# Phi by scans in all four stages of a Runge-Kutta recurrence, with TensorE's first correction amid its tiles

**Profiler page.** The page is one execution under the profiler, slowest core; times in us unless marked ns, Lnnn a source line. Parts: engine busy times, 40 slices in busy tenths (PEclk is TensorE's granted clock), DMA queues, the critical chain, the costliest instruction groups (busy, mean ns, idle before and its releaser), DMA issues. The chain is left out here.

```text
span 1168.3 us, 79489 instructions; the slowest of 8 cores (1162.2 to 1168.3 us)
## 1 busy us (share of the span) xinstructions
PE 1054.9 (90%) x30021; PEld 938.7 (80%) x30021; DVE 1100.3 (94%) x11363; ACT 617.4 (53%) x4360; POOL 453.1 (39%) x2109
## 2 busy tenths in 40 slices
PE   7888888888888888899999989999998889899898
PEld 5888788878888888899999988999988886466676
DVE  6999999999999999999999999999999995599997
ACT  4555555555555555544444445554445442488753
POOL 2444444444444444444444444444444442011100
PEclk9999999999999999999999999999999999899999
DMA  4111111120000001000000000000000000392000
GB/s 115 32 41 41 41 41 41 41 58 20 22 23 21 22 23 41 4 6 5 5 5 5 5 5 4 5 6 5 6 4 5 5 4 3 97 334 77 1 2 19
DMA packets 10434, 36.25 MB, mean 31 GB/s; under 512 B 1984, under 2 KB 4416, under 8 KB 9280
## 3 DMA queue, kind: packets, MB, share of 16 engines
q1 hardware_dynamic: 9888, 31.03, 8.8%
q10 hardware_dynamic: 160, 0.13, 0.0%
HBM read 28.53 MB, written 0.52 MB: 25 GB/s over the span
## 5 line engine op out<-in xcount | busy, mean ns | idle before, releaser
L311 PEld LDWEIGHTS osc_state<-osc_Tl,osc_CW 128*128 128x128 f16 x14336 | 502.6, 96 | 136.5 <-issue 124.1
L311 PE MATMUL osc_state<-osc_Tl,osc_CW 128*128 128x48 f16 x14336 | 592.5, 183 | 1.3 <-issue 1.3
L482 ACT ACTIVATE osc_T<-osc_state 128x2 f32<-128x2 f32 x2046 | 332.7, 173 | 412.7 <-PE osc_state L295 390.0
L295 PE MATMUL osc_state<-osc_Tl,osc_CW 128*128 128x48 f16 x2048 | 367.0, 183 | 88.7 <-DVE osc_Tl L719 83.9
L340 PE MATMUL osc_main<-osc_Th,osc_CW 128*128 128x48 f16 x8192 | 327.2, 183 | 3.9 <-DVE osc_CW L575 3.7
L719 DVE TENSOR_TENSOR osc_Tl<-osc_T,osc_Th 128x2 f16<-128x2 f32 x2048 | 312.7, 158 | 2.0 <-ACT osc_T L482 1.9
L340 PEld LDWEIGHTS osc_main<-osc_Th,osc_CW 128*128 128x128 f16 x8192 | 262.4, 96 | 5.4 <-DVE osc_CW L575 4.2
L485 ACT ACTIVATE osc_square<-osc_state 128x2 f32<-128x2 f32 x1536 | 245.8, 168 | 0.0
L295 PE MATMUL osc_state<-osc_phi,osc_ID 128*128 128x2 f16 x1536 | 241.7, 164 | 1.2 <-DVE osc_phi L728 0.6
L724 DVE SCALAR_TENSOR_TENSOR osc_cube<-osc_square,osc_state 128x2 f32<-128x2 f32 x1536 | 226.9, 148 | 0.0
L315 PEld LDWEIGHTS <-osc_CW 128*128 128x128 f16 x2048 | 196.0, 96 | 1.1 <-issue 0.6
(11 more groups left out here) (223 smaller groups left out, 1821.2 us busy)
## 6 DMA issues: line engine op xcount, KB each, us to landing
stage<-w_up SPq DMA_DIRECT2D x16, 512.0 KB, 4.2
RU<-moe_up SPq DMA_DIRECT2D x4, 2048.0 KB, 18.8
stage_down<-w_down SPq DMA_DIRECT2D x16, 256.0 KB, 3.0
RD<-moe_down SPq DMA_DIRECT2D x1, 4096.0 KB, 38.8
RD<-coup SPq DMA_DIRECT2D x1, 1024.0 KB, 6.0
att_KR<-att_qkp SPq DMA_DIRECT2D x16, 64.0 KB, 2.6
att_QR<-att_qkp SPq DMA_DIRECT2D x14, 64.0 KB, 2.6
wst<-w_qkv SPq DMA_DIRECT2D x1, 768.0 KB, 6.4
```

The source lines that it names most:

```text
L295: return pe.add_instruction(mybir.InstMatmult(name=nc.get_next_instruction_name(), start_tensor_calc=False, stop_tensor_calc=False, tile_s ...
L311: pe.matmul(out, weights, x, start=False, stop=False, skip_group_check=True)
L482: act.activation(T[:, 1 + t % 2 if s == 0 else 0, half[h]], source(h), ACT.Tanh, scale=unit).then_inc(tanh_ready, 1)
```

**Starting point.**

| what | before |
|---|---|
| time, median of 3 runs (lowest, highest) | 1169.85 us (1169.7, 1187.69) |
| profiled execution: its own time | 1170.09 us |
| its span, slowest core (all cores) | 1168.3 us (1162.2 to 1168.3) |
| busy: TensorE matmul, its weight load | 1054.9 us (90%), 938.7 us (80%) |
| busy: VectorE | 1100.3 us (94%), 11363 instructions |
| busy: ScalarE, GpSimd | 617.4 us (53%), 453.1 us (39%) |
| window 100 to 200 us: busy PE, DVE, ACT, POOL | 86.09, 98.40, 56.82, 46.11 us |
| window 500 to 600 us: busy PE, DVE, ACT, POOL | 97.76, 97.82, 48.28, 45.23 us |
| granted clock of TensorE in both windows | 1.00 |

**Computes.**

```python
def _derivative(q, p, drive, coupling, bias):
    i_couple = jnp.tanh(q) @ coupling.T
    dq = q - q ** 3 / 3.0 - p + drive + i_couple + bias
    dp = EPSILON * (q + ALPHA - BETA * p)
    return (dq, dp)

def _rk4_step(q, p, drive, coupling, bias):
    dq1, dp1 = _derivative(q, p, drive, coupling, bias)
    dq2, dp2 = _derivative(q + 0.5 * DT * dq1, p + 0.5 * DT * dp1, drive, coupling, bias)
    dq3, dp3 = _derivative(q + 0.5 * DT * dq2, p + 0.5 * DT * dp2, drive, coupling, bias)
    dq4, dp4 = _derivative(q + DT * dq3, p + DT * dp3, drive, coupling, bias)
    q_next = q + DT / 6.0 * (dq1 + 2 * dq2 + 2 * dq3 + dq4)
    p_next = p + DT / 6.0 * (dp1 + 2 * dp2 + 2 * dp3 + dp4)
    return jnp.clip(q_next, -CLAMP, CLAMP), jnp.clip(p_next, -CLAMP, CLAMP)
...
x = x + ffn(recurrence(cond, cond, x, coupling, bias), W1, W2, W3)
x = x + experts(attention(x, mask, ...), ...)
```

**Modification.** Stages 1 to 3 evaluate phi as stage 0 does. ScalarE copies each half of the state three times, behind its tanh, in place of the square; VectorE makes phi by one scan for each half and the cube in fp32 by one scan over both halves; GpSimd makes the negative of the cube, which is the last term of the next stage's scan. Stage 0 makes its cube by a scan too, and ScalarE's square of q is gone. On TensorE, in stages 1 to 3, the correction of the first half stands behind four tiles and that of the second half ahead of the last tile; the signals come from the last tile of each half, which is two columns wide. The zero operand of filler matmuls is a broadcast.

```diff
-                first_tile(0, 0, 0)
-                for m, k in ((0, 1), (1, 0), (1, 1), (2, 0), (2, 1), (3, 0)):
+                for m, k in ((0, 1), (1, 0), (1, 1)):
                     tile(m, k)
-                first_tile(0, 2, 1)
...
+                if s:
+                    correct(0)
+                    for m, k in ((2, 0), (2, 1)):
                         tile(m, k)
-                    correct(h)
+                    first_tile(0, 2, 1)
+                    for m, k in ((0, 3), (1, 2)):
+                        tile(m, k)
+                    last_tile(1, 3)
+                    for m, k in ((3, 0), (3, 1), (2, 2), (2, 3), (3, 2)):
+                        tile(m, k)
+                    correct(1)
+                    last_tile(3, 3)
+                else:
...
-                def square_of(h):
-                    act.activation(square[:, half[h]], source(h), ACT.Square, scale=(FINE * unit ** 3 / 3) ** 0.5).then_inc(square_ready, 1)
+                def copy_of(h):
+                    act.activation(by_power(of_state[:, (s - 1) % 2])[:, half[h], 1:4],
+                                   source(h).unsqueeze(2).to_broadcast([P, 2, 3]), ACT.Copy).then_inc(copy_ready, 1)
...
+            def evaluate(t, s, h):
+                of = of_state[:, (s - 1) % 2] if s else of_now[:, t % 2]
+                dve.tensor_tensor_scan(horner[:, of_half[h]], of[:, of_half[h]], terms[:, s, of_half[h]],
+                                       0.0, ALU.mult, ALU.add).then_inc(phi_ready, 1)
+
+            def cubed(t, s):
+                of = of_state[:, (s - 1) % 2] if s else of_now[:, t % 2]
+                dve.tensor_tensor_scan(cubes[:, s % 2], of, no_term[:, s], 0.0, ALU.mult, ALU.add).then_inc(cube_ready, 1)
+
+            def deltas_and_phis(t, s):
+                for h in range(2):
+                    delta(t, s, h)
+                    dve.wait_ge(copy_ready, 2 * ((STAGES - 1) * t + s - 1) + h + 1)
+                    if h == 0:
+                        dve.wait_ge(terms_ready, STAGES * t + s)
+                    evaluate(t, s, h)
...
             def second_stage(t):
-                row, n = R[:, t % 2], [0, 0]
-                for h in range(2):
-                    delta(t, 1, h)
-                    n[h] = own.mark(cubed(t, 1, h, FINE))
-                own.wait(n[0])
-                change(cube[:, 1], cube[:, 0], 0)
+                row = R[:, t % 2]
+                deltas_and_phis(t, 1)
+                cubed(t, 1)
                 dve.wait_ge(r_ready, t + 1)
                 own.mark(from_state(row[:, 0], 1, -PULL[1], row[:, 0]))
-                own.wait(n[1])
-                change(cube[:, 1], cube[:, 0], 1)
...
-                pool.wait_ge(phi_ready, 2 * STAGES * t + 2)
+                pool.wait_ge(q_ready, t + 1)
                 n = own.mark(pool.tensor_tensor(row, q_of(t).unsqueeze(1).to_broadcast([P, 5, DC]), of_q[:], ALU.mult))
+                pool.wait_ge(cube_ready, STAGES * t + 1)
+                pool.tensor_scalar_mul(term_of(1), cube_of(0), -1.0).then_inc(terms_ready, 1)
...
+                pool.wait_ge(cube_ready, STAGES * t + 2)
+                pool.tensor_scalar_mul(term_of(2), cube_of(1), -1.0).then_inc(terms_ready, 1)
...
                 pool.wait_ge(guess_ready, t + 1)
-                pool.tensor_tensor(before[:], cube[:, 0], row[:, 3], ALU.subtract).then_inc(before_ready, 1)
+                pool.wait_ge(cube_ready, STAGES * t + 3)
+                pool.tensor_tensor(term_of(3), row[:, 3], cube_of(2), ALU.subtract).then_inc(terms_ready, 1)
```

More of the change, by code:

```diff
@@ L184, in oscillator @@
         ID = sb("ID", [P, P], F16)
-        zero = sb("zero", [P, 512], F16)
+        zero = sb("zero", [P, P], F16)
         condS, biasS, biasM = sb("condS", [P, DC]), sb("biasS", [P, DC]), sb("biasM", [P, DC])
         T, Th, Tl = sb("T", [P, 3, DC]), sb("Th", [P, 2, DC], F16), sb("Tl", [P, 2, DC], F16)
[L189 to L193, removed]
+        horner, cubes = sb("horner", [P, DC * 4], F16), sb("cubes", [P, 2, DC * 4])
+        of_now, of_state = sb("of_now", [P, 2, DC * 4]), sb("of_state", [P, 2, DC * 4])
+        terms, no_term = sb("terms", [P, STAGES, DC * 4]), sb("no_term", [P, STAGES, DC * 4])
         last_q = sb("last_q", [P, DC])
@@ L202, in oscillator @@
         part, late = sb("part", [P, DC]), sb("late", [P, DC])
-        base, before = sb("base", [P, DC]), sb("before", [P, DC])
+        base = sb("base", [P, DC])
         hadS = sb("hadS", [P, P])
@@ L210, in oscillator @@
         setup_act, setup_dve, setup_pe = sem("setup_act"), sem("setup_dve"), sem("setup_pe")
[L211 removed]
+        state_ready, tanh_ready, copy_ready = sem("state_ready"), sem("tanh_ready"), sem("copy_ready")
         delta_ready, phi_ready, seed_ready, th_ready = sem("delta_ready"), sem("phi_ready"), sem("seed_ready"), sem("th_ready")
         main_ready, nd_ready, drive_split = sem("main_ready"), sem("nd_ready"), sem("drive_split")
[L214 removed]
+        q_ready, m_ready = sem("q_ready"), sem("m_ready")
         guess_ready, cube_ready = sem("guess_ready"), sem("cube_ready")
[L216 removed]
+        terms_ready, w_ready, r_ready = sem("terms_ready"), sem("w_ready"), sem("r_ready")
         dve_own, pool_own = sem("dve_own"), sem("pool_own")
@@ L275, in q_of, with cube_of @@
         def q_of(t):
-            return by_power(factors[:, t % 2])[:, :, 1]
+            return by_power(of_now[:, t % 2])[:, :, 1]
+        def cube_of(s):
+            return by_power(cubes[:, s % 2])[:, :, 3]
         main_sums = main_ps[:, :].rearrange("p (m n) -> p m n", n=LANE)[:, :, 0]
@@ L317, in first_tile, with last_tile @@
                     held(out, weights, x)
+                def last_tile(m, k):
+                    out, weights, x = operands(m, k)
+                    pe.matmul(out[:, 0:2], weights, x[:, 0:2], start=False, stop=False, skip_group_check=True).then_inc(state_ready, 1)
                 def correct(h):
-                    change = phi if s else by_power(horner)[:, :, 3]
                     pe.ldweights(ID[:])
                     pe.wait_ge(phi_ready, 2 * g + h + 1)
-                    held(bank_half(par, h), ID[:], change[:, half[h]]).then_inc(state_ready, 1)
+                    return held(bank_half(par, h), ID[:], by_power(horner)[:, half[h], 3])
                 first_tile(0, 0, 0)
-                for m, k in ((0, 1), (1, 0), (1, 1), (2, 0), (2, 1), (3, 0)):
+                for m, k in ((0, 1), (1, 0), (1, 1)):
                     tile(m, k)
-                first_tile(0, 2, 1)
-                for h, rest in enumerate((((0, 3), (1, 2), (1, 3)),
-                                          ((3, 1), (2, 2), (2, 3), (3, 2), (3, 3)))):
-                    for m, k in rest:
+                if s:
+                    correct(0)
+                    for m, k in ((2, 0), (2, 1)):
                         tile(m, k)
-                    correct(h)
+                    first_tile(0, 2, 1)
[7 more added lines that the diff above has]
+                else:
+                    for m, k in ((2, 0), (2, 1), (3, 0)):
+                        tile(m, k)
+                    first_tile(0, 2, 1)
+                    for m, k in ((0, 3), (1, 2), (1, 3), (3, 1)):
+                        tile(m, k)
+                    correct(0).then_inc(state_ready, 1)
+                    for m, k in ((2, 2), (2, 3), (3, 2), (3, 3)):
+                        tile(m, k)
+                    correct(1).then_inc(state_ready, 1)
             def couple_main(t, first, last):
@@ L354, in keep_busy @@
                 for _ in range(times):
-                    pe.matmul(gu_ps[:, 0:width], zero[:, 0:P], zero[:, 0:width], start=True, stop=True, skip_group_check=True)
+                    pe.matmul(gu_ps[:, 0:width], zero[:], zero[:, 0:1].to_broadcast([P, width]), start=True, stop=True, skip_group_check=True)
             def kick():
-                pe.matmul(acc0[:, :], zero[:, 0:P], zero[:, :], start=True, stop=True)
+                pe.matmul(acc0[:, :], zero[:], zero[:, 0:1].to_broadcast([P, 512]), start=True, stop=True)
             def project(n, first, last):
@@ L432, in _ @@
             for b in range(4):
-                last = pe.matmul(state[:, b, :], zero[:, 0:P], zero[:], start=True, stop=True)
+                last = pe.matmul(state[:, b, :], zero[:], zero[:, 0:1].to_broadcast([P, 512]), start=True, stop=True)
             last.then_inc(setup_pe, 1)
@@ L491, in stage_of @@
                     if s:
[L492 to L496, removed]
+                        copy_of(h)
             act.wait_ge(setup_dve, 4)
@@ L587, in _ @@
             n = own.mark(dve.tensor_tensor(base[:], start_n[:], condS[:], ALU.mult))
-            dve.memset(factors[:], 0.0)
+            dve.memset(of_now[:], 0.0)
+            dve.memset(of_state[:], 0.0)
             own.wait(n)
             n = own.mark(dve.scalar_tensor_tensor(start_n[:], condS[:], -(DIFF + FINE), base[:], ALU.mult, ALU.add))
```

(79 more changed lines are left out.)

6 lines of the change are left out of this document (removed).

**Effect.** The kernel now needs 5.1% more time.

The changed kernel took 1229.55 us (median of 4 runs, 1228.25 to 1230.55) against 1169.78 us for the kernel before: 1.051 times its time, 95% interval 1.048 to 1.053. It is slower by 59.8 us. The profiled execution took 1229.59 us, with a span of 1227.7 us on its slowest core, core 6.

The account below looks back on a forecast made before the run. It took a serial loop of 256 steps of four stages, with VectorE barely keeping pace, as the bound; 3 x 0.035 + 0.02 - 0.03 = 0.095 us a step, about 24 us, gave 1145 us, range 1128 to 1170 us.

Parts of the forecast that it names:

- the price of the new chain: Cube scan, GpSimd negative of 224 ns, next scan in stages 1 to 3: a cost of 0.03 us a step.
- at the time of need: The new chain's end: just when needed in stages 2 and 3, and 0.03 us late in stage 1.
- The rival: GpSimd's negatives come 0.05 us late in every stage, second subtraction waits behind first scan; about 1180 us; no own chance.
- a gain of 0.125 us: Per step, before the new chain's cost: 3 x 0.035 us from stages 1 to 3 plus 0.02 us from stage 0.
- Stages 1 to 3 shorter by 0.03 to 0.04 us: Each stage: about 0.03 us from the earlier first-half signal on TensorE, 0.04 us net on VectorE where the side job fills it.
- Stage 0 shorter by 0.02 us: Stage 0 loses the wait for ScalarE's square, a gain of about 0.02 us a step.

**Why the prediction was wrong.**

It forecast 1145 us, a gain of 25 us; measured were 1229.55 us, a loss of 59.8 us.

**The main cause of the loss** is the wait of the first scan of phi, in stages 1 to 3, for GpSimd's negative of the old cube. The change places that scan ahead of the second subtraction on VectorE, and the correction that it feeds amid the tiles on TensorE, so all that follows waits too. With the scans taking a constant in the negative's place, and the work of every engine left as it was, the kernel took 1170.32 us: 59.2 of the 59.8 us are this wait.

**The failed step** is the price of the new chain (cube scan, GpSimd's negative, next scan). It was put at 0.03 us a step: "just at the time of need in stages 2 and 3, and 0.03 us late in stage 1". It cost 0.231 us a step: without the wait stages 1, 2 and 3 were shorter by 0.077, 0.074 and 0.080 us. The first scan follows its subtraction by a mean of 0.182, 0.142 and 0.157 us in stages 1, 2 and 3, against 0.073 us without the wait. It is 0.11, 0.07 and 0.08 us late.

Of the chain the prediction gave one duration, 224 ns for the negative. By the means of the changed trace, stage 1's chain into stage 2 goes like this: the cube's scan starts 0.425 us behind the stage's first subtraction and lasts 0.175 us; GpSimd starts 0.090 us after its end; the negative is recorded with 0.313 us; the next scan starts 0.122 us after the end of that. Two things were left out. The first is the handing over to GpSimd and back, 0.21 us, nearly as much as the 224 ns. It is there in every stage. Stage 1 is late without any stretch of its negative, which took 227 ns; there the cube's scan ahead of it took 230 ns. The negative of stage 2's cube also takes a row that VectorE multiplies behind the cube's scan, and starts 0.15 us after that scan's end.

The second is that the negative is stretched where a side job of VectorE runs beside it. Split by whether VectorE's 128x128 operation starts within 0.35 us of it, the mean durations in the changed kernel, in the window 100 to 900 us, are:

```
negative of stage 1's cube: with side job 344 ns (147 of them), without 228 ns (56)
negative of stage 2's cube: with side job 296 ns (186 of them), without 207 ns (18)
```

The stretch is not spread evenly. Of stage 1's negatives the 93 beside a side job of lines 637, 678, 693, 700 and 705, which reads two tiles of SBUF, took 387 ns, and the 30 beside one of lines 664 and 709, which reads one input from PSUM, took 227 ns, as long as those with no side job; the other 24 lie between 226 and 389 ns. This decides stages 2 and 3. Of time steps 20 to 239, 55 have both negatives unstretched (228 and 206 ns), 120 have both stretched (385 and 313 ns):

| time steps of the changed kernel | scan behind subtraction, stage 1 | 2 | 3 | stage 1 | 2 | 3 | step, us |
|---|---|---|---|---|---|---|---|
| both unstretched | 0.198 | 0.082 | 0.099 | 0.995 | 0.885 | 0.923 | 3.816 |
| both stretched | 0.178 | 0.195 | 0.179 | 0.978 | 1.003 | 0.997 | 3.994 |

So "at the time of need" was nearly right for stages 2 and 3 where the negative kept its length, and wrong where it did not. The stretch works through the wait alone: in the kernel whose scans take no negative, whose negatives are stretched alike, the same two groups of steps take 3.703 and 3.701 us. Over all steps the mean is 3.929 us, so about half of the 0.228 us is there without any stretch, most of it in stage 1, and the other half, 3.929 less 3.816 us, is the stretch.

In stages 1 to 3 the chain runs beside the stages as a chain of its own. Cube scans stand behind the scans of phi, so from stage 1's first scan to stage 2's it takes 0.158 us to the second scan, 0.085 to the cube's, then 0.175, 0.090, 0.313 and 0.122, in sum 0.943 us, against the 0.88 us that stage 2 takes without the wait. With 228 ns for the negative the same sum is 0.858 us, an estimate from these means, and the scan is in time. Stage 0 starts the chain afresh: its first scan starts 0.33 us behind the first subtraction with the wait and without.

**The rival was right in kind and too small.** It had the negatives late by 0.05 us in every stage, three times a step, and 1180 us. Its sum also counts the 0.03 us of stage 1 twice: by its own terms 3 x 0.05 against a gain of 0.125 us leaves 0.025 us a step, some 1176 us. It put the price on the second subtraction, queued behind the held scan. The runs put most of it on TensorE's correction: with both subtractions ahead of the scans and the correction still amid the tiles the kernel took 1267.44 us, and its stage 1, where the scan was as late as in the changed kernel and the second subtraction 0.20 us earlier, still took 0.970 us against 0.983; with the same order of VectorE and the corrections last, it took 1202.65 us.

**"Stages 1 to 3 shorter by 0.03 to 0.04 us"** held for stages 2 and 3 once the wait was gone: 0.912 to 0.881 us and 0.927 to 0.897 us. It failed for stage 1, 0.907 to 0.906 us. Without GpSimd's three negatives that stage too fell, to 0.877 us, so the gain is there and goes with GpSimd's negatives; by which way they take it back no run separates.

**"Stage 0 shorter by 0.02 us"** had the wrong sign: it grew by 0.059 us, 15 us in all. ScalarE's square is gone, but the cube's scan takes 230 ns there and 175 to 182 ns in the other stages. GpSimd's 128x20 multiplication, which the change lets start 0.22 us earlier, runs beside it. Moved behind the scans again it left the scan at 177 ns, and stage 0 went from 1.017 to 0.968 us, the kernel from 1170.32 to 1162.28 us. The Trainium skill, "SBUF — State Buffer", section "Who interferes with whom", says that a VectorE instruction with two SBUF inputs contends with a GpSimd instruction that reads SBUF. The 230 and 177 ns agree with it, and so do the negatives: 387 ns beside a side job with two SBUF inputs, 227 ns beside one with an input from PSUM.

What is left of stage 0, 0.968 against 0.955 us before, is not tested. In the traces its first correction starts 0.549 us behind the first subtraction and started at 0.528 before. It follows the first scan of phi by 0.215 to 0.219 us in the kernel before, the changed one and every edit of that, so it waits for the scan and not for the one tile more that the changed stage 0 has ahead of it. The scan comes later (0.332 against 0.309 us) because it stands behind the second subtraction, which is 0.186 us behind the first and was 0.154. The first half's signal of stage 3 was moved one matmul ahead and the second half's was not.

The sum, then: 0.062 us of loss in stage 0 and 0.062 us of gain in stages 1 to 3 cancel (3.701 us a step without the wait, 3.701 before), and the wait stands alone with 0.228 us a step. That they cancel so exactly is chance; the forecast had them at 0.125 us of gain together.

What stays open: why GpSimd's hand-over back takes 0.12 us by the records. Spans of GpSimd are rough there, and a part of it may belong to the instruction.

**What to carry to other kernels.**

A value that goes from engine A to engine B and back, once in each turn of a loop, is a chain of its own. Add its instructions, both hand-overs and the order of the queues on either side, and compare the sum with the length of a turn. Take each instruction's duration with what will run beside it, not alone: here the same negative took 227 or 387 ns, and with it half of the loss came or stayed away. Move a dependent instruction forward in an in-order queue, as the correction amid the tiles, only where its operand is early by a margin, and count work given to an idle engine where that engine reads SBUF beside VectorE or has a product behind it that others wait for.

**What the runs showed of the hardware.**

- VectorE's scan of 128x16 in fp32 from two SBUF inputs took 229 ns beside GpSimd's 128x20 multiplication and 177 ns with that moved away.
- In the other direction GpSimd's 128x4 negative took 387 ns beside a 128x128 operation of VectorE with two SBUF inputs, 227 ns beside one that reads one of its inputs from PSUM, and 228 ns with neither.
- From the end of a VectorE instruction to the start of the GpSimd instruction that waits for it about 0.09 us passed, and back 0.11 to 0.12 us; from VectorE to TensorE 0.05 us (a subtraction of 0.153 us, first tile 0.206 us behind its start).
- A scan of 128x8 costs VectorE little more than a multiplication of 128x2: 171 against 148 ns recorded, and the next instruction starts 0.08 to 0.09 against 0.07 us later.
- A copy of a half with three outputs for each input on ScalarE (128x6) takes 171 ns, the square of 128x2 took 168 ns: by the records the wider output is nearly free.
